# Four PSUM banks for the up products of a mixture stage, with ups and downs in groups of four

**Profiler page.** The page is one execution under the profiler, slowest core; times in us unless marked ns, Lnnn a source line. Parts: engine busy times, 40 slices in busy tenths (PEclk is TensorE's granted clock), DMA queues, the critical chain, the costliest instruction groups (busy, mean ns, idle before and its releaser), DMA issues.

```text
span 1052.9 us, 20503 instructions
## 1 busy us (share of the span) xinstructions
PE 956.7 (91%) x5964; PEld 612.7 (58%) x5964; DVE 660.6 (63%) x1864; ACT 547.1 (52%) x1065; POOL 491.1 (47%) x779
## 2 busy tenths in 40 slices
PE   0479999999998888879999999999999999999998
PEld 0456666666665555556666666665555555555554
DVE  1586888887887888877888878873333434343311
ACT  0234555555555555535555555565555555555554
POOL 0026454554547888974545455453333333333310
PEclk9868999999999999999999999999999999999999
DMA  8930000000001212200000000000000000000000
GB/s 8 254 108 1 2 0 0 0 0 0 1 1 49 58 55 60 61 21 2 1 0 0 0 0 1 1 1 7 16 11 15 10 12 13 10 15 10 16 11 21
DMA packets 31309, 22.35 MB, mean 21 GB/s; under 512 B 14498, under 2 KB 26914, under 8 KB 31266
## 3 DMA queue, kind: packets, MB, share of 16 engines
q1 hardware_dynamic: 31266, 21.81, 9.5%
HBM read 17.54 MB, written 4.26 MB: 21 GB/s over the span
## 4 chain that ended last, share of the span: by engine, by line
PE 70%; DVE 10%; POOL 7%; issue 5%; DMA 4%; ACT 2%; DVEq 0%; SPq 0%; POOLq 0%
PE bank L1178 12%; PE bank L1158 7%; PE bank L1004 6%; PE bank L1013 6%; DVE nmax L735 6%; PE bank L1005 6%; PE bank L979 5%; PE bank L1159 5%; PE bank L928 5%; PE bank L992 4%; PE bank L953 3%; POOL stat L375 2%; DMA pos<-posn 2%; PE bank L1135 2%; PE bank L1168 2%
## 5 line engine op out<-in xcount | busy, mean ns | idle before, releaser
L560 ACT ACTIVATE PT<-bank 128x512 f32<-128x512 f32 x256 | 142.2, 595 | 99.9 <-PE bank L1159 99.1
L735 DVE TENSOR_REDUCE nmax<-bank 128x1 fp32r<-128x512 f32 x256 | 164.9, 686 | 34.0 <-PE bank L979 29.5
L382 POOL TENSOR_TENSOR XN<-XC,stat 128x252 f32<-128x252 f32 x128 | 85.3, 667 | 214.0 <-PE bank L1013 209.0
L511 ACT ACTIVATE PT<-bank 128x512 f32<-128x512 f32 x256 | 139.1, 595 | 46.1 <-PE bank L1005 46.1
L375 POOL TENSOR_TENSOR stat<-stat,half 128x4 f32<-128x4 f32 x128 | 134.3, 1049 | 38.0 <-DVE stat L653 35.4
L795 DVE TENSOR_TENSOR H<-H,bank 128x256 f32 (+1 forms) x64 | 26.9, 421 | 186.8 <-PE bank L958 186.8
L1013 PE MATMUL bank<-PT,XN 128*64 128x256 f32 x1024 | 138.3, 392 | 0.0
L1178 PE MATMUL bank<-PT,W 128*64 128x256 f32 x1024 | 137.2, 388 | 0.0
L387 POOL TENSOR_TENSOR XS<-XC,stat 128x252 fp32r<-128x252 f32 x128 | 77.3, 604 | 103.6 <-PE bank L928 103.6
L1158 PE MATMUL bank<-X,WH 128*128 128x512 f32 x256 | 116.0, 453 | 1.0 <-ACT K L551 0.8
L1004 PE MATMUL bank<-QH,X 128*128 128x512 f32 x256 | 115.8, 452 | 0.6 <-ACT Q L504 0.4
(11 more groups left out here) (124 smaller groups left out, 1620.1 us busy)
## 6 DMA issues: line engine op xcount, KB each, us to landing
WR<-experts SPq DMA_DIRECT2D x64, 129.0 KB, 2.1
PT<-ids SPq DMA_DIRECT2D x16, 256.0 KB, 5.3
out<-H SPq DMA_DIRECT2D x32, 128.0 KB, 1.7
posb<-pos SPq DMA_DIRECT2D x16, 192.0 KB, 5.7
W<-pack SPq DMA_DIRECT2D x5, 263.0 KB, 6.4
W<-pack SPq DMA_DIRECT2D x1, 262.5 KB, 9.7
W<-pack SPq DMA_DIRECT2D x1, 65.0 KB, 4.7
tk<-tokens SPq DMA_DIRECT2D x1, 64.0 KB, 4.5
```

The costliest lines, as they stand in the source:

```text
L511: sc_.activation(PT[:, par, kt, :], bank[4 + kt % 2][:, :], ACT.Exp, scale=SCALE).then_inc(s.e_ready, 1)
L560: sc_.activation(G[:, e, :], bank[3 + e % 2][:, :], ACT.Gelu).then_inc(f1.gelu_ready, 1)
L735: v.tensor_reduce(nmax[:, par, t:t + 1], bank[2 + t % 2][:, :], axis=AX, op=ALU.max, negate=True).then_inc(s.max_ready, 1)
```

**Timings so far.**

- median of 3 runs: 1053.97 us (1051.72 to 1054.2)
- the profiled execution: 1054.74 us, of which 1052.9 us span
- mean granted TensorE clock: 0.980
- busy over the whole span: PE 956.7 us (91%), DVE 660.6, ACT 547.1, POOL 491.1
- last stage (the mixture), from its first up at 707.35: 345.55 us to the end
- in it, busy: PE 335.18 us, ACT 186.41, DVE 116.81, POOL 104.68

**Reference program.**

```python
h = h + _L1_ffn_ref(_layernorm(h), Wg, bg, W1, b1, W2, b2)

def _L1_ffn_ref(x, Wg, bg, W1, b1, W2, b2):      # E = 8 experts, H = 128, K = 2
    gate_scores = x @ Wg + bg
    _, idx = top_k(gate_scores, K)
    mask = one_hot(idx, E).sum(axis=-2)
    h = gelu(einsum('td,edh->teh', xf, W1) + b1, approximate=False)
    y = einsum('teh,ehd->ted', h, W2) + b2
    return einsum('ted,te->td', y, mf)           # only the two chosen experts count
```

**Change tried.** The ups take turns in four banks, 2, 3, 4 and 7, and up e waits for gelu e-4. To free them, the gate products and the turned masks share bank 1, one after the other, and the turn and the turn back share bank 0; each pair has the waits that keep its two users apart. PE's order for sequence i becomes: ups 0 to 3; gate of i+1; downs 4 to 7 of i-1; ups 4 to 7; masks of i+1; turn back of i-1; bias; downs 0 to 3; turn of i+2. On ACT `masks(i+1)` comes behind all eight gelus. On DVE the addition of sequence i-1 comes behind the gate chain of i+1, where that of i-2 came ahead of it.

```diff
+UP = (2, 3, 4, 7)
...
-                sc_.activation(K2[D:D + 2 * NEXP1, par, :], bank[2][D:D + 2 * NEXP1, :],
+                sc_.activation(K2[D:D + 2 * NEXP1, par, :], bank[1][D:D + 2 * NEXP1, :],
...
-                sc_.activation(G[:, e, :], bank[3 + e % 2][:, :], ACT.Gelu).then_inc(f1.gelu_ready, 1)
+                sc_.activation(G[:, e, :], bank[UP[e % 4]][:, :], ACT.Gelu).then_inc(f1.gelu_ready, 1)
...
             def ffn1(i, par):                       # ScalarE
                 for e in range(4):
                     gelu(i, e)
                 if not known(i) or i >= 1:
                     evac_o(f1, a1, bank[6 - par], i - 1, 1 - par)
-                gelu(i, 4)
-                gelu(i, 5)
+                for e in range(4, NEXP1):
+                    gelu(i, e)
                 if has(i + 1):
                     masks(i + 1, 1 - par)
-                gelu(i, 6)
-                gelu(i, 7)
...
             def ffn1(i, par):                       # VectorE
-                if not known(i) or i >= 2:
-                    add_back(f1, i - 2)
                 if has(i + 1):
                     gate_sum(i + 1)
                     gate_sort(i + 1, lambda: copy_xh(i + 1, 1 - par))
                     gate_choose(i + 1, lambda: sum_on(f1, None, i + 5, 1 - par))
                     gate_masks(i + 1)
+                if not known(i) or i >= 1:
+                    add_back(f1, i - 1)
                 squares_on(f1, None, i + 4, par)
...
-                    o = bank[7][:, 0:NT * D].rearrange("p (h j d) -> p j h d", h=2, d=D)
+                    if s is f1:                     # turn_back
+                        pe.wait_ge(f1.x2_ready, i + 3 if has(i + 2) else NSEQ)
+                    o = bank[0 if s is f1 else 7][:, 0:NT * D].rearrange("p (h j d) -> p j h d", h=2, d=D)
...
             def gate_scores(i, par):
                 pe.wait_ge(f1.x2_ready, i + 1)
                 if not known(i) or i >= 1:
-                    pe.wait_ge(f1.mk_ready, i)
+                    pe.wait_ge(f1.m2_ready, i)
...
             def turn_masks(i, par):
                 pe.wait_ge(f1.mk_ready, i + 1)
-                if not known(i) or i >= 1:
-                    pe.wait_ge(f1.m2_ready, i)
...
             def up(i, par, e):
-                if e >= 2:
-                    pe.wait_ge(f1.gelu_ready, i * NEXP1 + (e - 1))
+                if e >= 4:
+                    pe.wait_ge(f1.gelu_ready, i * NEXP1 + (e - 3))
                 elif not known(i) or i >= 1:
-                    pe.wait_ge(f1.gelu_ready, i * NEXP1 + (e - 1))
+                    pe.wait_ge(f1.gelu_ready, i * NEXP1 + (e - 3))
+                elif e == 3:
+                    pe.wait_ge(a1.h_done, NSEQ)
...
             def ffn1(i, par):                       # TensorE
-                for e in range(NEXP1):
+                for e in range(4):
                     up(i, par, e)
-                    if e == 0 and has(i + 1):
-                        gate_scores(i + 1, 1 - par)
-                    if e == 1 and (not known(i) or i >= 1):
-                        down(i - 1, 1 - par, NEXP1 - 2)
-                        down(i - 1, 1 - par, NEXP1 - 1)
-                    if e == 3:
-                        down_bias(i, par)
-                    if e == 3 or e == 5 or e == 7:
-                        down(i, par, e - 3)
-                        down(i, par, e - 2)
-                    if e == 5 and has(i + 1):
-                        turn_masks(i + 1, 1 - par)
-                    if e == 7 and (not known(i) or i >= 1):
-                        turn_back(f1, a1, i - 1, 1 - par)
+                if has(i + 1):
+                    gate_scores(i + 1, 1 - par)
+                if not known(i) or i >= 1:
+                    for e in range(4, NEXP1):
+                        down(i - 1, 1 - par, e)
+                for e in range(4, NEXP1):
+                    up(i, par, e)
+                if has(i + 1):
+                    turn_masks(i + 1, 1 - par)
+                if not known(i) or i >= 1:
+                    turn_back(f1, a1, i - 1, 1 - par)
+                down_bias(i, par)
+                for e in range(4):
+                    down(i, par, e)
                 if has(i + 2):
                     pe.wait_ge(f1.x2_ready, i + 2)
+                    if not known(i) or i >= 1:
+                        pe.wait_ge(f1.h_done, i)
                     turn(f1, i + 2, par)
...
-            down(NSEQ - 1, 1, NEXP1 - 2)
-            down(NSEQ - 1, 1, NEXP1 - 1)
+            for e in range(4, NEXP1):
+                down(NSEQ - 1, 1, e)
```

More of the change, by code:

```diff
@@ L794, in add_back @@
                 dve.wait_ge(s.back_ps, i + 1)
-                v.tensor_tensor(hb(i), hb(i), bank[7][:, 0:NT * D].rearrange("p (t d) -> p t d", t=NT),
+                src = bank[0] if s is f1 else bank[7]
+                v.tensor_tensor(hb(i), hb(i), src[:, 0:NT * D].rearrange("p (t d) -> p t d", t=NT),
                                 ALU.add).then_inc(s.h_done, 1)
@@ L879, in ffn1 @@
                     gate_masks(i + 1)
+                if not known(i) or i >= 1:
+                    add_back(f1, i - 1)
                 squares_on(f1, None, i + 4, par)
             sweep(dve, ffn1)
-            add_back(f1, NSEQ - 2)
             add_back(f1, NSEQ - 1)
@@ L1140, in turn_masks @@
                 pe.wait_ge(f1.mk_ready, i + 1)
-                if not known(i) or i >= 1:
-                    pe.wait_ge(f1.m2_ready, i)
                 for t in range(NT):
-                    last = mm(bank[2][:, t * P:(t + 1) * P], MK[:, t, :], IB[:, :], start=True, stop=True)
+                    last = mm(bank[1][:, t * P:(t + 1) * P], MK[:, t, :], IB[:, :], start=True, stop=True)
                 last.then_inc(f1.mt_ps, 1)
@@ L1151, in up @@
                     pe.wait_ge(f1.m2_ready, i + 1)
-                if e >= 2:
-                    pe.wait_ge(f1.gelu_ready, i * NEXP1 + (e - 1))
+                if e >= 4:
+                    pe.wait_ge(f1.gelu_ready, i * NEXP1 + (e - 3))
                 elif not known(i) or i >= 1:
-                    pe.wait_ge(f1.gelu_ready, i * NEXP1 + (e - 1))
+                    pe.wait_ge(f1.gelu_ready, i * NEXP1 + (e - 3))
+                elif e == 3:
+                    pe.wait_ge(a1.h_done, NSEQ)
                 a = e * HID
-                o = bank[3 + e % 2][:, :]
+                o = bank[UP[e % 4]][:, :]
                 mm(o, WH[:, a:a + HID], X2[:, par, :], start=True, stop=False)
```

**After the run.** Run time went down by 3.6%.

The changed kernel took 1016.11 us (median of 4 runs, 1012.45 to 1017.92) against 1054.09 for the kernel before in the same rounds: a ratio of 0.9637, 95% interval 0.9604 to 0.9671. The forecast was 1016.2 us, faster. The profiled execution took 1015.07 us, 1013.3 of it span.

The account below looks back on a forecast made before the run. TensorE sets the pace: a sequence's steps sum to 9.50 us against 10.747, and 29 x 1.25 + 0.3 + 1.2 = 37.8 us saved gives 1016.2 us. The forecast's own range is 1011 to 1023 us.

Parts of the forecast that it names:

- The wait: TensorE before the gate products, waiting for ScalarE's input copy: marked 0.22 us, said to cost 0.38 us a sequence.
- the borders: TensorE steps between 128-column ups and 64-column downs or bias: about 0.1 us each, another 0.1 at a run's first up.
- The second rival: TensorE weight loads never overlap a running matmul, so regrouping returns only the visible wait: 11.4 us, 1043 us; chance 6%.
- One premise there: In arguing about overlapping weight loads on TensorE: ups and downs all use the rows of the whole array.
- The two neighbours without a row: TensorE's masks before turn back and turn back before bias, unseen in the old trace; priced by durations 0.21 and 0.28 us.
- the bound: Allowance on the masks and turn back steps of TensorE: one border of 0.1 us less to two more.
- The gate chain's cover: Time by which VectorE's masks are ready before TensorE asks for them: shrinks to about 0.4 us, thinnest in the schedule.
- The first rival: VectorE's gate chain, stretched by GpSimd collisions, makes masks late: 6 to 24 us given back, 1030 us as middle; chance 14%.
- Bank 0: Shared by turn back, VectorE's addition and turn: the added wait at the turn is covered by 1.6 us.

Follow-up runs that it names:

- runs of two: Changed kernel with its four banks, but ups and downs in runs of two again (eight runs instead of four): 1040.19 us, 10.256 us a sequence.
- squares in the chain: Changed kernel with VectorE's three squares instructions moved inside the gate chain, ahead of the mask instructions: 1021.37 us, 9.611 us a sequence.
- second sum: Changed kernel with one more row sum of 0.42 us, its result unused, inside VectorE's gate chain: 1017.66 us, 9.552 us a sequence.
- addition held back: Changed kernel with VectorE's squares and seven unused row sums ahead of the addition of the turned-back output: 1041.88 us, 10.437 us a sequence.
- two banks: Changed kernel with its order, but ups alternating in two banks, each waiting for the gelu two before: 1054.40 us, 10.650 us a sequence.

**Why the prediction was right.**

It held in total, and so did nearly all of its parts:

| step | forecast, us | measured, us |
|---|---|---|
| ups 0 to 3 | 1.96 | 1.96 |
| gate to downs | 0.44 | 0.44 |
| downs 4 to 7 | 1.89 | 1.88 |
| ups 4 to 7 | 1.98 | 1.99 |
| masks | 0.21 | 0.24 |
| turn back | 0.28 | 0.31 |
| bias and downs 0 to 3 | 2.33 | 2.32 |
| turn | 0.41 | 0.41 |
| a sequence | 9.50 | 9.55 |
| saved in the first sequence | 0.3 | 1.06 |
| saved in the last but one | 1.2 | 1.16 |
| saved in the last | 0 | 0.40 |

The wait and the borders: right, and they add up as the step-by-step sum said. Moving the gate alone gave 0.56, the runs give 0.63 on top of that (10.186 - 9.552). How the sum splits was not quite as the prediction put it. The wait cost more than 0.38, because the step behind it was longer too: from the gate to the next matmul 0.47 us where the gate had waited (868.04 to 868.51) and 0.36 where it had not (707.89 to 708.25), so about 0.49 in all. And the 0.1 of a first up behind downs goes with the columns: two downs and that first step take 1.35 us before (869.15 to 870.50) and 1.09 in the same kernel with downs of 128 columns (859.03 to 860.12). Wait and columns, 0.49 and 0.69, are then all but 0.01 of the 1.19.

The second rival, that a weight load is paid wherever a matmul stands, is refuted by runs of two. Beside it: the rule of the Trainium skill (TensorE: Matmul & The Clock Gate, Part 3, The mechanism), loads overlapping only across different row groups, would have made runs of two as fast as runs of four; the runs here do not agree. That section also names loads into a background weight buffer as pulled ahead, which the prediction left out and with which the overlap in the earlier trace rows would agree. One premise there was not exact: the low part of an up, and the bias, use 80 rows of the array (80*128 and 80*64).

The two neighbours without a row: masks before turn back, and turn back before the bias, cost 0.06 more than the sum took, inside the bound. That is the whole difference between 9.50 and 9.55.

The first sequence was mis-sized: it saved 1.06 us, since the chain there took 3.26 from gate to masks (706.94 to 710.20) and not the 3.84 of a later sequence. The prediction's own sum for it, 8.75, was also rounded up to 9.0; it took 8.25. The last sequence, put at nothing, saved 0.40.

The sum of the forecast was 37.8 us; the stage gave 345.55 - 308.30 = 37.25. That they lie so close is partly luck: the twenty-nine sequences gave 34.63 us instead of 36.25, and the first and the last made up for 1.16 of it. That the medians agree to 0.1 us is luck too, with runs from 1012.45 to 1017.92.

The gate chain's cover: 0.4 was forecast (the prediction's own times, 5.80 and 6.27, give 0.47), 0.57 measured, and squares in the chain show where it ends; second sum, meant to stay inside it, did not lengthen the chain at all. The first rival's mechanism, collisions with GpSimd, is real (0.76 for the squares instead of 0.41), but no collision came on top of the old one in the changed kernel: its first mask instruction still takes 0.59. The Trainium skill (SBUF — State Buffer, Who interferes with whom) says that a VectorE instruction with both inputs in SBUF contends with a GpSimd one that reads SBUF; the squares read their input twice from there, and the trace agrees.

Bank 0: forecast 1.6 us of cover, measured 1.44 with the addition held back (the changed kernel's own rows, addition over at 854.44 and turn at 856.11, have 1.67), and the place of the wait is the one named.

**What to carry to other kernels.**

Read a busy matmul engine start to start: the largest gain here lay in steps of 0.33 us instead of 0.24 that no wait marked, wherever matmuls of 128 and of 64 output columns met. Order the work so that matmuls of one shape stand together, and give the longer runs as many output banks as they need; neither half alone gained anything here beyond the gate's wait. Before pricing work that is put into a chain, look whether an instruction there is being held up: such a time takes work for nothing, as a row sum of 0.42 us did here.

**What the runs showed of the hardware that was not expected.**

An idle mark shows less than a wait costs: 0.22 us marked at the gate against 0.38 lost by its step and 0.49 with the step behind it, and in two banks 0.29 marked against 0.45 and 0.55.

Of two engines that collide, either can be the one held up: GpSimd's centring took 0.92 us where it began 0.03 ahead of the squares (850.05, squares at 850.08), and the squares took 0.76 where the centring had begun 0.14 ahead of them. The 0.03 is small for GpSimd's rows, whose times are rough, so which of the two was really first there is not shown.

In runs of two, the step from the last turn to up 0 was 0.41 us in some sequences and 0.56 in others, always at the end of a pair in the looped part; the timeline shows nothing that it waits for, and the changed kernel has no such difference. With the addition held back the same step is 0.41 and 0.69, and in two banks all looped sequences take 10.68 us and those written out 10.55, without a longer step there. The cause stays open.
